# 42-channel pointwise and gate products as quarter products from the raw input

## The diff under test

The weight columns of the 42-channel pointwise and gate products move beside `FR`, in plain float32 and scaled, once for each half of the partitions. `pointwise` and `gate42` now multiply the raw input by them, as products of 64 partitions by 64 outputs, in place of three float32r products from `H`. The mean, which `P` and `H` carry, enters as a bias `bu`, made once an image by `fold_mean`. Partitions 0 to 41 now hold the upper four rows of a tile and 64 to 105 the lower four, so that `U` has 6 rows and not 9; views of `m`, `o`, `r` and `k_R42` follow. The small output product (`wout`) is plain float32 on two quarters, and its high and low parts (`fh42` on ScalarE, `fl42` on VectorE) are gone. On TensorE the small products of a tile stand in two runs.

```diff
-W_CONV, W_U, W_G42, W_GATE, W_FR, NWP = 0, 640, 746, 852, 980, 1150
+W_CONV, W_GATE, W_FR, W_U, W_G42, NWP = 0, 640, 768, 938, 1002, 1150
...
-    k["k_R42"] = Rb.reshape(128, 2, 4, 2, 8).transpose(0, 3, 2, 1, 4).reshape(128, 128)
+    k["k_R42"] = Rb.reshape(128, 2, 2, 4, 8).transpose(0, 2, 3, 1, 4).reshape(128, 128)
...
-    FR = at("FR", [128, HID])
+    FR = at("FR", [128, HID + 128])
+    bu = at("bu", [128, 2])
...
-    raw = [at(f"raw{i}", [128, 10, 258]) for i in range(3)]
+    offset[0] = off_r - 64
+    rawf = [at(f"raw{i}", [128, 2584]) for i in range(3)]
+    raw = [t[:, 1:2581].rearrange("c (r w) -> c r w", w=258) for t in rawf]
+    rawb = [t[:, 0:2580].rearrange("c (r w) -> c r w", w=258) for t in rawf]
...
-    U = [at(f"U{i}", [106, 9, 130]) for i in range(2)]
+    U = [at(f"U{i}", [106, 6, 130]) for i in range(2)]
...
-        def pointwise(t, k):
+        def pointwise(t):
             if t >= NT:
                 return
-            if k == 0:
-                h_there(e, b, t)
+            st, dt = divmod(t, 2)
+            e.wait_ge(sem["p1"], NT * b + t + 1)
+            lo, hi = slice(0, 64), slice(64, 128)
+            for k, src in ((0, raw[st % 3][lo]), (1, rawb[st % 3][hi])):
+                hf = (lo, hi)[k]
+                if t:
+                    e.wait_ge(sem["ge"], 2 * (NT * b + t - 1) + k + 1)
+                for p in range(2):
+                    r = 4 * p + 3 * k
+                    ins = e.matmul(ps[k][64 * p:64 * p + 64, 0:390], FR[hf, HID:HID + 64],
+                                   src[:, r:r + 3, 128 * dt:128 * dt + 130], start=True, stop=True, skip_group_check=True)
+                ins.then_inc(sem["um"], 1)
+
+        def gate42(t):
+            st, dt = divmod(t, 2)
             if t:
-                if k < 2:
-                    e.wait_ge(sem["ge"], 2 * (NT * b + t - 1) + k + 1)
-                else:
-                    e.wait_ge(sem["ge42"], NT * b + t)
-            for pw_, px in PARTS:
-                ins = e.matmul(ps[(0, 1, 5)[k]][0:106, 0:390], w(pw_, W_U, 106), HH[t % 2][:, px, 390 * k:390 * k + 390],
-                               start=(pw_ == 0 and px == 0), stop=(pw_ == 1))
-            ins.then_inc(sem["um"], 1)
-
-        def gate42(t):
-            e.wait_ge(sem["uc"], 3 * (NT * b + t) + 3)
-            for pw_, px in PARTS:
-                ins = e.matmul(ps[5][0:106, :], w(pw_, W_G42, 106), Hh[t % 2][px][:, 1:8:2, 1:129],
-                               start=(pw_ == 0 and px == 0), stop=(pw_ == 1))
+                e.wait_ge(sem["ge42"], NT * b + t)
+            else:
+                e.wait_ge(sem["ub"], b + 1)
+            for p in range(2):
+                hf = slice(64 * p, 64 * p + 64)
+                ins = e.matmul(ps[5][hf, :], FR[hf, HID + 64:HID + 128],
+                               raw[st % 3][hf, 1 + 4 * p:5 + 4 * p, 128 * dt + 1 - p:128 * dt + 129 - p],
+                               start=True, stop=True, skip_group_check=True)
             ins.then_inc(sem["gate42"], 1)
+
+        def fold_mean():
+            for k in range(2):
+                for p in range(2):
+                    hf = slice(64 * p, 64 * p + 64)
+                    ins = e.matmul(ps[5][hf, k:k + 1], FR[hf, HID + 64 * k:HID + 64 * k + 64], nm[hf], start=True, stop=True,
+                                   skip_group_check=True)
+            ins.then_inc(sem["fb"], 1)
...
-            m = F128[s][:].rearrange("c i (a q w) -> c q a i w", q=2, w=64)
+            m = F128[s][:].rearrange("c i (q a w) -> c q a i w", q=2, w=64)
+            e.wait_ge(sem["fu42"], NT * b + t + 1)
             for p in range(2):
-                e.matmul(ps[4][64 * p:64 * p + 64, :], woA, m[:, p], start=True, stop=False, skip_group_check=True)
-            e.wait_ge(sem["fl42"], NT * b + t + 1)
-            for w, x in PARTS:
-                ins = e.matmul(ps[4][:], WO[w][:], FP42[s][x][:], start=False, stop=(w == 1), skip_group_check=True)
+                k, hf = slice(64 * p, 64 * p + HL), slice(64 * p, 64 * p + 64)
+                e.matmul(ps[4][hf, :], wo42[k, hf], F42[s][k, :], start=True, stop=False, skip_group_check=True)
+            for p in range(2):
+                ins = e.matmul(ps[4][64 * p:64 * p + 64, :], woA, m[:, p], start=False, stop=True, skip_group_check=True)
             ins.then_inc(sem["wout"], 1)
...
-        gate42(0)
         for t in range(NT):
             if t:
                 gate(t, 0)
                 gate(t, 1)
                 conv(t, 0, range(2, 5))
+                conv(t, 1, range(5))
             forward(t + 2)
-            if t:
-                conv(t, 1, range(5))
             finv(t)
+            pointwise(t + 1)
             point(t + 1, 0)
-            if t:
-                gate42(t)
-            pointwise(t + 1, 0)
-            pointwise(t + 1, 1)
+            gate42(t)
             if t == NT - 1:
                 finv42(t)
             wout(t - 1)
-            pointwise(t + 1, 2)
-            conv(t + 1, 0, range(1))
+            conv(t + 1, 0, range(2))
             point(t + 1, 1)
             if t < NT - 1:
                 finv42(t)
-            conv(t + 1, 0, range(1, 2))
         wout(NT - 1)
...
-            e.activation(G42[t % 2][:], ps[5][0:106, :], ACT.Gelu).then_inc(sem["ge42"], 1)
-
-        def fh42(t):
-            if t < 0:
-                return
-            e.wait_ge(sem["fu42"], NT * b + t + 1)
-            if t >= 2:
-                e.wait_ge(sem["wout"], NT * b + t - 1)
-            e.activation(FP42[t % 2][0][:], F42[t % 2][:], ACT.Copy).then_inc(sem["fh42"], 1)
+            e.activation(G42[t % 2][:], ps[5][0:106, :], ACT.Gelu, bias=bu[0:106, 1:2]).then_inc(sem["ge42"], 1)
 
         def uc(t, k):
             if t >= NT:
                 return
-            e.wait_ge(sem["um"], 3 * (NT * b + t) + k + 1)
+            e.wait_ge(sem["um"], 2 * (NT * b + t) + k + 1)
             if t >= 2 and k == 0:
                 e.wait_ge(sem["tap"], 9 * (NT * b + t - 1))
-            e.activation(U[t % 2][:, 3 * k:3 * k + 3, :].rearrange("c r w -> c (r w)"), ps[(0, 1, 5)[k]][0:106, 0:390],
-                         ACT.Copy).then_inc(sem["uc"], 1)
+            e.activation(U[t % 2][:, 3 * k:3 * k + 3, :].rearrange("c r w -> c (r w)"), ps[k][0:106, 0:390],
+                         ACT.Identity, bias=bu[0:106, 0:1]).then_inc(sem["uc"], 1)
...
             ge(t, 0)
             ge(t, 1)
-            fh42(t - 1)
-            coefficients(t + 2)
             if b and t in (0, 1, 2, 4):
                 for i in (0, 1) if t in (0, 2) else (2, 3):
                     interleave(e, b - 1, NG - 2 + (t >= 2), i)
             if t >= 3 and t % 2:
                 columns((t - 3) // 2)
-            ge42(t)
+            coefficients(t + 2)
             uc(t + 1, 0)
             uc(t + 1, 1)
+            ge42(t)
             p1(e, b, t + 2)
-            uc(t + 1, 2)
             rows(t + 2)
-        fh42(NT - 1)
...
-        e.activation(WO[0][:], wo42, ACT.Copy)
-        e.activation(FR[:], LW[:, W_FR:NWP], ACT.Identity, scale=ga[:, 0:1])
+        e.activation(FR[:], LW[:, W_FR:W_FR + HID + 128], ACT.Identity, scale=ga[:, 0:1])
         e.activation(WP[0][:], LW[:, 0:W_FR], ACT.Identity, scale=ga[:, 0:1]).then_inc(sem["wp0"], 1)
 
     def wp2(e, b):
         e.wait_ge(sem["wp0"], b + 1)
-        e.tensor_tensor(WO[1][:], wo42, WO[0][:].bitcast(F32), ALU.subtract)
         e.scalar_tensor_tensor(WP[1][:], LW[:, 0:W_FR], ga[:, 0:1], WP[0][:].bitcast(F32), ALU.mult,
                                ALU.subtract).then_inc(sem["wp"], 1)
...
-                u = U[t % 2][:, y:y + 7:2, x:x + 128]
+                u = U[t % 2][:, y:y + 4, x:x + 128]
                 if i == 0:
-                    e.wait_ge(sem["uc"], 3 * (NT * b + t) + 3)
+                    e.wait_ge(sem["uc"], 2 * (NT * b + t) + 2)
+                    if t >= 2:
+                        e.wait_ge(sem["wout"], NT * b + t - 1)
                     ins = e.tensor_scalar(o, u, wd[0:106, 0:1], None, ALU.mult)
...
-        def fl42(t):
-            if t < 0:
-                return
-            e.wait_ge(sem["fh42"], NT * b + t + 1)
-            if t >= 2:
-                e.wait_ge(sem["wout"], NT * b + t - 1)
-            e.tensor_tensor(FP42[t % 2][1][:], F42[t % 2][:], FP42[t % 2][0][:].bitcast(F32),
-                            ALU.subtract).then_inc(sem["fl42"], 1)
...
-                o = x1h[st % 2].rearrange("c p (a q) w -> c q p a w", q=2)[:, p, :, :, 64 * dt:64 * dt + 64]
+                o = x1h[st % 2].rearrange("c p (q a) w -> c q p a w", q=2)[:, p, :, :, 64 * dt:64 * dt + 64]
                 u = ps[4][64 * p:64 * p + 64, :].rearrange("c (a w p) -> c p a w", a=4, p=2)
-                r = raw[st % 3][0:64, 1 + p:8 + p:2, 128 * dt + 1:128 * dt + 129].rearrange("c r (w p) -> c p r w", p=2)
+                r = raw[st % 3][0:64, 1 + 4 * p:5 + 4 * p, 128 * dt + 1:128 * dt + 129].rearrange("c r (w p) -> c p r w", p=2)
...
-            fl42(t - 1)
```

(40 more changed lines are left out.)

## The program it belongs to

```python
# layer 0, per image; gn = group normalisation, here one scale and one mean per channel
h = einsum('oi,bihw->bohw', w_in, gn(x))            # 3 * 170 channels
gate, x_sp, x_fr = split(h, 3, axis=1)              # 170 channels each
sp = depthwise_conv3x3(x_sp, w_dw)                  # zero padding, 170 groups
fr = irfft2(rfft2(patches8x8(x_fr)) * fft_weight)
x = x + einsum('oi,bihw->bohw', w_out, gelu(gate) * (sp + fr))
# layer 1: layer norm, two state-space scans (rows and columns), feed-forward, fusion
x = x + layer1(gn(x))
```

## The kernel as it stood

| | before |
|---|---|
| median of 3 runs | 9466.48 us |
| the profiled execution's own time | 9465.56 us |
| span of its profile | 9463.8 us |
| TensorE (PE) busy | 8729.7 us, 92% |
| VectorE (DVE) busy | 8174.7 us, 86% |
| ScalarE (ACT) busy | 5391.1 us, 57% |
| GpSimd (POOL) busy | 1616.1 us, 17% |
| chain that ended last, by engine | PE 79%, DVE 11%, issue 4% |
| granted TensorE clock, mean | 0.969 |
| one tile of layer 0 | 16.36 us |

### Profiler output for the unedited kernel

The page is one execution under the profiler, slowest core; times in us unless marked ns, Lnnn a source line. Parts: engine busy times, 40 slices in busy tenths (PEclk is TensorE's granted clock), DMA queues, the critical chain, the costliest instruction groups (busy, mean ns, idle before and its releaser), DMA issues.

```text
span 9463.8 us, 203022 instructions
## 1 busy us (share of the span) xinstructions
PE 8729.7 (92%) x81958; PEld 5940.0 (63%) x81958; DVE 8174.7 (86%) x11463; ACT 5391.1 (57%) x8539; POOL 1616.1 (17%) x1824
## 2 busy tenths in 40 slices
PE   1899989999899998998989999899998999889998
PEld 1577755656577775665657777465565777656565
DVE  7799989888799998888869999887886999898886
ACT  0455556566655555556765555645675555565666
POOL 0000003333300001232420000223341000023333
PEclk9899999999999999999999999999999999999999
DMA  4788876585688887558568888756666777675755
GB/s 109 169 177 181 179 171 219 178 253 154 166 178 177 183 178 208 181 170 252 163 165 181 179 182 168 237 159 207 201 179 148 165 165 164 151 227 178 250 161 154
DMA packets 1370032, 1719.03 MB, mean 182 GB/s; under 512 B 849788, under 2 KB 1081356, under 8 KB 1283852
## 3 DMA queue, kind: packets, MB, share of 16 engines
q1 hardware_dynamic: 1369100, 1706.04, 71.1%
HBM read 852.77 MB, written 514.86 MB: 145 GB/s over the span
## 4 chain that ended last, share of the span: by engine, by line
PE 79%; DVE 11%; issue 4%; ACT 2%; DMA 2%; SPq 1%; POOL 1%; DVEq 0%; ACTq 0%; POOLq 0%
PE ps L868 16%; PE ps L1781 15%; PE ps L1794 7%; PE ps L1805 5%; PE ps L882 4%; PE ps L832 3%; PE ps L1429 3%; PE ps L901 3%; PE ps L916 3%; PE ps L931 3%; PE ps L862 2%; PE ps L842 2%; PE ps L934 2%; PE ps L889 2%; DVE S L1563 2%
## 5 line engine op out<-in xcount | busy, mean ns | idle before, releaser
L1174 DVE SCALAR_TENSOR_TENSOR F<-U,LW,F 106x512 f32<-106x512 f32 x2048 | 1538.0, 751 | 63.6
L1781 PE MATMUL ps<-fp,Dwr 128*128 128x512 f32 x6144 | 1549.2, 401 | 1.7 <-DVE tt L1549 1.7
L1781 PEld LDWEIGHTS ps<-fp,Dwr 128*128 128x128 f32 x6144 | 1115.4, 188 | 618.0 <-ACT x L1870 291.3
L868 PE MATMUL ps<-P,WP 128*128 128x512 f32 x3072 | 922.7, 423 | 55.5 <-DMA H<-P 54.4
L1870 ACT ACTIVATE x<-ps,cst 128x512 f32<-128x512 f32 x512 | 351.8, 687 | 1038.3 <-PE ps L1794 1034.2
L1794 PE MATMUL ps<-XP,Cwr 128*128 128x512 f32 x3072 | 805.2, 399 | 82.4 <-DVE XP L1916 82.4
L1042 ACT ACTIVATE xr<-P 64x1024 fp32r<-64x1024 f32 x512 | 544.3, 1063 | 476.8 <-DVE P L1143 463.1
L868 PE MATMUL ps<-H,WP 128*128 128x512 f32 x3072 | 811.5, 399 | 0.0
L1927 DVE SCALAR_TENSOR_TENSOR x<-fx,g,x 128x512 f32<-128x512 f32 x512 | 383.0, 748 | 470.0 <-ACT x L1870 469.6
L1429 PE MATMUL ps<-fp,Bwr 128*128 128x512 f32 x3072 | 776.1, 403 | 1.2 <-DVE tt L1549 0.6
L1746 POOL TENSOR_TENSOR ah<-tW,ah 128x256 f32<-128x256 f32 x512 | 590.0, 1178 | 993.4 <-DVE tW L1934 992.1
(11 more groups left out here) (302 smaller groups left out, 17719.2 us busy)
## 6 DMA issues: line engine op xcount, KB each, us to landing
H<-P SPq DMA_DIRECT2D x512, 585.0 KB, 7.3
raw<-x SPq DMA_DIRECT2D x240, 640.0 KB, 9.4
fx_d<-fx SPq DMA_DIRECT2D x112, 1024.0 KB, 6.6
fl_d<-fp SPq DMA_DIRECT2D x112, 1024.0 KB, 7.0
fp<-fl_d SPq DMA_DIRECT2D x112, 1024.0 KB, 6.3
fx<-fx_d SPq DMA_DIRECT2D x112, 1024.0 KB, 5.4
XT<-xT SPq DMA_DIRECT2D x256, 256.0 KB, 7.4
x1h_d<-xo SPq DMA_DIRECT2D x256, 256.0 KB, 9.2
```

Source lines behind the costliest of these rows:

```text
L868: e.matmul(ps[2 + i][:], w(pw_, W_CONV + 128 * j, 128), m, start=(j == 0 and pw_ == 0 and px == 0), stop=False)
L1174: ins = e.scalar_tensor_tensor(o, u, wd[0:106, i:i + 1], o, ALU.mult, ALU.add)
L1781: ins = e.matmul(bank(m)[:], Dwr[:, w, c:c + 128], fq[n % 2][x][:, s2, :], start=(s2 == 0 and w == 0 and x == 0), stop=False)
```

## A guess before measuring

The prediction took TensorE and VectorE in layer 0 as nearly level, both needing about 15.4 us a tile after the change. Saving 0.85 us x 256 tiles = 218 us gave 9248 us, range 9190 to 9330 us.

## On the chip

The edit saved 2.9% of the run time.

The kernel after the change took 9189.63 us (median of 4 runs, 9184.81 to 9196.77) against 9468.69 us of the kernel before beside it. The ratio is 0.9707, 95% interval 0.969 to 0.9724: faster by 279 us. The profiled execution has a span of 9187.9 us at a mean granted clock of 0.968.

A forecast was written before the change was run, and what follows sets the result against it.

The forecast's parts named there:

- Pointwise: Layer 0, TensorE: four quarter products of 390 columns take roughly 0.75 us in place of 1.74 us, 1.0 us saved.
- Gate and small output: Layer 0, TensorE: the new pairs take 0.85 to 1.0 us each, a loss of 0.1 to 0.4 us together.
- Fewer changes between small and full products: Layer 0, TensorE: fewer switches between small and full products give back 0.1 to 0.3 us.
- VectorE as the cap: Layer 0: VectorE and TensorE both land near 15.4 us, so 15.4 to 15.6 us a tile, except in the last image.
- The net 0.9 us of TensorE: Layer 0: TensorE's gains and losses together save 0.9 us, so it needs about 15.4 us a tile.
- VectorE's floor: Layer 0: a 16.36 us tile without the 0.68 us subtraction and 0.32 us output wait, put at 15.4 us.
- The further loss up to 15.6 us: Layer 0: upper end of the expected tile time of 15.4 to 15.6 us.
- The fold of the mean: The new fold of the mean costs a few microseconds in all.
- The rival: Quarter products run one after another: 3.8 us more a tile, kernel about 10440 us; chance of slower 0.03.

## Afterwards

### Why the prediction was right, with a gain that was sized too small

The direction, the mechanism and most terms held: 279 us were gained where 218 us were forecast (9248 us), and the measured 9189.63 us lies at the very lower edge of the stated range (9190 to 9330 us), 0.4 us outside it.

**The main cause.** In layer 0 TensorE was busy without a gap (500 of 500 us), and the change took 1.07 us out of its 16.37 us a tile, 1.03 us of it in the 42-channel pointwise product: nine full-array float32r products of 390 columns took 1.70 us from start to start, four plain float32 quarter products of 390 columns take 0.67 us. With only the pointwise product put back as nine full products, the kernel took 9534.68 us, 345 us more than the kernel after, or 1.35 us a tile: 1.12 us for the products themselves, 0.17 us for the small products around them, and the rest mostly waits for `H`, which the new pointwise does not read.

Two things are in the 1.03 us, and no run separates them. `U` has 6 rows in place of 9, so one of three groups of products is gone, which took 0.54 us. The two groups that are left, 780 columns, took 1.16 us as six full products and take 0.67 us on quarters, 0.49 us less.

**Pointwise, forecast 1.74 us down to about 0.75 us.** Right: 1.70 us down to 0.67 us. The Trainium skill ("TensorEngine Tiling (Array Packing)", Tiling Modes) says that the array can be run as four independent 64x64 tiles. The trace agrees: two products of 512 columns on two quarters take 0.86 us, and four of 390 columns on four quarters 0.67 us, the same 1.7 ns per column, so the number of quarters at work does not lengthen it. The 1.0 us saved holds the dropped third group too (0.54 us), and so it is not what the quarters alone are worth.

**Gate and small output, forecast a loss of 0.1 to 0.4 us.** Right: 0.07 us and 0.19 us, 0.26 us together. With the small output product changed alone in the kernel before, the time rose by 69 us, to 9531.79 us, and the tile by 0.31 us: 0.21 us in this product and 0.09 us in the pointwise group behind it.

**Fewer changes between small and full products, forecast 0.1 to 0.3 us.** The upper end came true, and it is part of the miss: with the small products spread as they had been, the kernel after took 9288.86 us, 99 us more. That is 0.32 us in each tile, 80 us in all, and 14 us between the images. The Trainium skill ("TensorEngine Tiling (Array Packing)", Tiling Modes, Key Properties) says that a change of the tiling mode drains the engine; the trace agrees as far as the cost goes, since the same six full products take 1.56 us behind small ones and 1.44 us behind full ones, and the forward transform 0.62 us ahead of full ones and 0.52 us ahead of small ones.

**VectorE as the cap, forecast tile of 15.4 to 15.6 us.** This step failed by size. That both engines would land at the same place was right: with a subtraction of 0.6 us given back to VectorE, the tile became 15.92 us in the first three images, TensorE idled and the kernel took 9305.65 us; with 0.5 us taken from VectorE instead (most of one depthwise tap left out), nothing moved (9183.26 us). But both floors are 15.3 us: TensorE's is the 15.30 us of its list, which the last image shows, and VectorE's is 15.92 less 0.60, or 15.32 us. The net 0.9 us of TensorE was 1.07 us. VectorE's floor had been worked out as 16.36 - 0.68 - 0.32 = 15.36 us and was rounded up, and that it came so near owes something to luck: 0.68 us is the length of the subtraction, which takes 0.60 us from its start to the next, while the stretch with the 0.32 us wait, from the two taps ahead of the residual addition to the addition, shrank by 0.41 us (1.85 us before, 1.44 us after). The further loss up to 15.6 us, for waits of the two on each other, did not come: the tile runs at 15.34 us. Of the 61 us missed, about 38 us are this and the grouping (256 us gained in the tiles for 218 us forecast), and about 20 us lie outside the tiles, 18 us of them between the images, where nothing had been forecast. The fold of the mean, forecast at a few microseconds in all, does not show, as the stretches outside the tiles became shorter.

**What VectorE's lost subtraction was worth.** Alone, nothing: with the small output product changed alone in the kernel before, which takes the subtraction away, TensorE stayed full and VectorE's wait ahead of the residual addition grew from 0.32 to 1.05 us. Behind TensorE's saving it is worth 116 us: with it, VectorE held the tile at 15.92 us in three of the four images. The two savings are not added; the second makes room for the first.

**The rival** was that quarter products run one after another (about 10440 us). It is ruled out by the starts: the four pointwise products of the kernel after start within 0.04 us of each other, and the group takes 0.67 us.

What is left open: most of the 18 us between images goes with the two runs of small products, since 14 us came back when these were spread, but how is not shown. Early in the second to fourth image TensorE waited 5.4 to 5.6 us for the tile `XT` before and 1.4 to 2.6 us after, and 4.7 to 6.0 us with the small products spread.

### What to carry to other kernels

Where a contraction and its outputs both fit in 64, compare three float32r products over the full array with plain float32 ones on quarters: with two quarters in use it is a draw or a small loss (0.86 or 0.98 us against 0.79 us), with all four it is a gain (0.67 us against 1.16 us for the same columns). A layout that needs fewer rows is worth as much: the third group that fell away had cost 0.54 us. Put such products next to each other, since every change between small and full costs around 0.1 us on either side. When two engines are nearly level, read both floors first: work taken from the second engine alone gives nothing, and left in place it would have capped the gain.

### What the runs showed of the hardware that was not expected

- Two quarter products that write different halves of the same PSUM bank, from different halves of the partitions, still run side by side. The gate pair does so in 0.86 us, 1.7 ns per column, the pace of four products in two banks. The Trainium skill ("TensorEngine Tiling (Array Packing)", Gotcha 1: PSUM Pressure) says that different row tiles cannot use one PSUM bank at the same time; in this trace they cost nothing for it, and the measurement decides. Products from different halves into the same partitions of one bank were not tried. Windows view of the kernel after, first of the four pointwise products alone, then of the gate pair alone (window, length, busy of PE and PEld, clock); each product leaves two records, and the first ones of all start within the 0.04 us of the first window:

```profile
3004.70:3004.74 0.04, 0.03 (x4) 0.04 (x8) 1.00 1.58 358
3004.74:3005.04 0.30, 0.30 (x4) 0.13 (x8) 1.00 1.06 255
3005.94:3005.98 0.04, 0.03 (x2) 0.04 (x4) 1.00 0.94 333
3005.98:3006.37 0.39, 0.39 (x2) 0.12 (x2) 1.00 1.00 273
```
- A wait costs more than its length when the clock falls after it. In the kernel before TensorE stood 5.63 us for `XT`; the six convolution products that followed the first small group took 2.7 us from start to start and not 1.5 us, at a granted clock of 0.50, the 1.2 GHz level. In the kernel after, behind a wait of 2.57 us for `XT`, the clock stayed at 1.00. Windows view of the kernel before, the wait and what followed:

```profile
2609.00:2613.00 4.00, 0.00 (x0) 0.00 (x0) 2.58 (x4) 0.00 (x0) 0.00 (x0) 0.97 0.94 233
2614.60:2618.60 4.00, 4.00 (x13) 3.13 (x11) 0.00 (x0) 3.19 (x4) 0.00 (x0) 0.50 0.02 4
```
- A full VectorE shows 98% busy, not 100%: 489.74 of 500 us with no wait for another engine. A floor worked out from busy time alone was 0.3 us a tile too low here (15.65 us against the 15.92 us measured with the subtraction given back).
